# Window attention in fp32: another order of TensorE's groups of matmuls, with four instead of eight changes between whole-array and half-array work

**Profiler page.** One profiled execution on the slowest core, in us unless ns is written; L12 is line 12 of the kernel. 1 busy time (PEld: TensorE's weight loads), 2 busy tenths in 40 slices (PEclk: granted clock), 3 DMA queues, 4 the chain that ended last, 5 costly groups with the idle time before them and its releaser, 6 DMA issues. The chain is left out here.

```text
span 8718.5 us, 343377 instructions
## 1 busy us (share of the span) xinstructions
PE 7835.1 (90%) x115691; PEld 6526.6 (75%) x115691; DVE 6170.4 (71%) x11808; ACT 5828.4 (67%) x10835; POOL 5255.3 (60%) x4155
## 2 busy tenths in 40 slices
PE   7999999999999999999999999999997677777776
PEld 5877777777777777777777777777786566676665
DVE  6888887887888888788778787788886344444443
ACT  5666666666666666666666666666665777787776
POOL 4666666666666666666666666666665444555444
PEclk9999999999999999999999999999998888988888
DMA  4322222222222222222222222223233788888887
GB/s 124 82 77 77 77 78 74 76 77 76 76 77 78 77 77 77 74 78 76 76 74 77 75 78 75 76 74 78 77 78 96 164 186 178 182 179 183 183 187 152
DMA packets 1097641, 879.52 MB, mean 101 GB/s; under 512 B 958885, under 2 KB 981976, under 8 KB 1091844
## 3 DMA queue, kind: packets, MB, share of 16 engines
q1 hardware_dynamic: 1092868, 850.63, 40.6%
q0 software_dynamic: 3584, 13.69, 0.4%
HBM read 509.56 MB, written 355.49 MB: 99 GB/s over the span
## 5 line engine op out<-in xcount | busy, mean ns | idle before, releaser
L548 ACT ACTIVATE k_sb<-psum,b_keys 32x392 f32<-32x392 f32 x2048 | 1144.3, 581 | 1176.9 <-PE psum L936 1125.7
L1281 PE MATMUL psum<-z,band 128*64 128x112 f32 x24576 | 1409.9, 272 | 562.6 <-ACT z L1258 433.3
L1281 PEld LDWEIGHTS psum<-z,band 128*64 128x64 f32 x24576 | 1274.8, 144 | 697.6 <-ACT z L1258 561.0
L1258 ACT ACTIVATE z<-y_img,rows 128x116 f32<-128x116 f32 x3072 | 1483.1, 581 | 432.5 <-DMA y_img<-y_patch 328.0
L488 POOL TENSOR_TENSOR y_dev<-y_strip,pivot_row 112x672 f32<-112x672 f32 x480 | 772.8, 1610 | 1449.9 <-DVE y_strip L785 1449.9
L1290 POOL TENSOR_TENSOR y_img<-gated_z,y_img 128x464 f32<-128x464 f32 x512 | 954.4, 1888 | 1006.2 <-DVE gated_z L1311 1006.1
L456 POOL TENSOR_TENSOR t_sb<-t_sb,mx 113x441 f32<-113x441 f32 (+1 forms) x1536 | 1256.5, 844 | 344.9 <-DVE mx L754 344.8
L936 PE MATMUL psum<-k_sb,q_sb 96*49 96x147 f32 x16384 | 1360.6, 298 | 2.7 <-issue 2.0
L1311 DVE SCALAR_TENSOR_TENSOR gated_z<-psum,small,z 128x464 f32<-128x464 f32 x768 | 538.4, 701 | 1126.2 <-PE psum L1281 1124.9
L936 PEld LDWEIGHTS psum<-k_sb,q_sb 96*49 96x49 f32 x16384 | 992.7, 127 | 305.6 <-issue 294.6
L746 DVE TENSOR_TENSOR t_sb<-psum,bias_sb 113x441 f32<-113x441 f32 (+1 forms) x1536 | 855.8, 557 | 231.8 <-PE psum L936 230.1
(11 more groups left out here) (94 smaller groups left out, 12577.8 us busy)
## 6 DMA issues: line engine op xcount, KB each, us to landing
y_img<-y_patch SPq DMA_DIRECT2D x128, 1392.0 KB, 22.4
out<-y_img SPq DMA_DIRECT2D x512, 294.0 KB
xres<-in_x SPq DMA_DIRECT2D x485, 252.0 KB
xin<-in_x SPq DMA_DIRECT2D x470, 252.0 KB
y_patch<-y_strip SPq DMA_DIRECT2D x1152, 70.9 KB
y_patch<-y_strip SPq DMA_DIRECT2D x384, 73.5 KB
y_patch<-y_strip SPq DMA_DIRECT2D x288, 60.8 KB
xres<-in_x SPq DMA_DIRECT2D x485, 34.1 KB
```

Of the source, the lines that this page charges most:

```text
L548: nc.scalar.activation(dst, src, ACT.Identity, bias=shift).then_inc(k_evac[h][i], 1)
L1258: zz = nc.scalar.activation(z[g % 3][:, i, :], img[:, c, :], ACT.Identity, bias=rows[u][:, 2, c:c + 1], scale=rows[u][:, 1, c:c + 1])
L1281: mm = nc.tensor.matmul(conv_bank(g)[rows_, BLK * i + b0:BLK * i + b0 + OUTB], band[:, block, CG * g + i, rows_], z[g % 3][:, i, NWB * blo ...
```

**Old kernel.**

- median of 3 runs: 8734.3 us (8708.98 to 8743.65)
- the profiled execution's time, its span: 8720.33 us, 8718.5 us
- PE busy: 7835.1 us (90%)
- DVE busy: 6170.4 us (71%)
- ACT busy: 5828.4 us (67%)
- POOL busy: 5255.3 us (60%)
- granted PE clock, whole span: 0.935

**Task.**

```python
# layer 0, v = group_norm(x), rolled by (-3, -3), cut into windows of 49 tokens
qkv = (xw @ qkv_w + qkv_b).reshape(BnW, 49, 3, 3, 32).transpose(2, 0, 3, 1, 4)
q, k, v = (qkv[0] * scale, qkv[1], qkv[2])
attn = softmax(einsum('bhnd,bhmd->bhnm', q, k) + bias + mask)
out  = einsum('bhnm,bhmd->bhnd', attn, v) @ proj_w + proj_b
y    = x + rolled_back(out)
# layer 1, z = group_norm(y)
out  = y + (conv5x5_per_channel(z) * alpha + bias) * z + z
```

**Modification.** On PE the order within a step was: P2 | weighted values 1, scores 3, keys, scores 2, weighted values 2 | output transpose 1, queries, output transpose 2 | values | input transpose 1 | projection | P1, input transpose 2 | next scores 1 | (P2 of the next step). A bar is a change between whole-array and half-array work. It becomes: P2 | weighted values 1, scores 3, keys, scores 2, weighted values 2 | output transpose 1, queries, output transpose 2, input transpose 1 | values, projection, next scores 1 | P1, input transpose 2. In each image's second step the sums of y stand ahead of the output transposes. ACT evacuates the transposed input ahead of the exponentials, and DVE adds the bias to the next scores ahead of its part of the transposed input. No instruction of arithmetic is added or removed.

```diff
 # ACT, per step
+                    if ahead:
+                        evac_xT(t + NW + 1, ahead_of(n, j)[1], t + 2)
                     for i in range(NCH):
                         exponentials(t, i)
-                    if ahead:
-                        evac_xT(t + NW + 1, ahead_of(n, j)[1], t + 2)
 # DVE, per step
+                    if more:
+                        add_bias(t + 1, 0, 0 if last else kind_of(j + 1 if isinstance(j, int) else j))
                     if ahead:
                         move_xT(t + NW + 1, ahead_of(n, j)[1], t + 2)
-                    if more:
-                        add_bias(t + 1, 0, 0 if last else kind_of(j + 1 if isinstance(j, int) else j))
 # PE, per step
                     if end_near and ahead:
                         transpose_x_last(*ahead_of(n, j), t)
+                    if second:
+                        after(pe, bias_added[0], t)
+                        y_sums(n - 1)
                     if prev:
                         transpose_o(t - 1, 0)
                     if more:
@@
                     if prev:
                         transpose_o(t - 1, 1)
-                    if second:
-                        after(pe, bias_added[0], t)
-                        y_sums(n - 1)
                     if last:
                         after(pe, on_done[0], t, 1)
                         if more:
                             pivot_form(n + 1)
                         row_forms(n + 1)
-                    if more:
-                        if end_near and ahead:
-                            pe.wait_ge(x_stats, 2 * NW * (n + 2))
-                        values(t + 1)
                     if ahead:
                         if second:
                             pe.wait_ge(y_moments_done, 5 * n - 4)
                         if end_near:
                             pe.wait_ge(x_stats, 2 * NW * (n + 2))
                         transpose_x(*ahead_of(n, j), t, 0)
+                    if more:
+                        values(t + 1)
                     if end_near:
                         after(pe, on_done[0], t, 1)
                         group_means(n + 1)
@@
                     if end_near:
                         group_spreads(n + 1)
+                    if second and not ahead:
+                        pe.wait_ge(y_moments_done, 5 * n - 4)
+                    if more:
+                        scores(t + 1, 0, transposed + 1 if ahead else transposed)
+                    if end_near:
                         pe.wait_ge(agg_dve, 3 * (n + 2))
                     if last:
                         pe.wait_ge(rows_evac, n + 1)
@@
                     transpose_p(t, 0, 1)
                     if ahead:
                         transpose_x(*ahead_of(n, j), t, 1)
-                    if second and not ahead:
-                        pe.wait_ge(y_moments_done, 5 * n - 4)
-                    if more:
-                        scores(t + 1, 0, transposed + 1 if ahead else transposed)
```

**Predicted.** PE was taken to bound the first stage; 180 us saved over 512 steps, less 30 to 60 us of waits and a little at image ends, left about 135 us net, so 8600 us, range 8525 to 8700.

**Outcome.** The edit cost 0.67% of the run time.

| | before | changed |
|---|---|---|
| median | 8707.21 us (8 runs, 8685.22 to 8743.65) | 8771.05 us (8 runs, 8751.95 to 8807.78) |
| ratio | | 1.0067, 95% interval 1.0042 to 1.0093 |
| span of the profiled execution | 8718.5 us | 8750.2 us |
| PE busy | 7835.1 us (90%) | 7653.2 us (87%) |
| granted PE clock | 0.935 | 0.932 |

The change made the kernel slower by 0.67%, about 64 us by the medians. PE's busy time fell by 182 us all the same. The eight runs of the kernel before include the three of its page, whose median was 8734.3 us. The two profiled executions lie only 32 us apart, so what is read from the profiles shows about half of the loss.

A forecast was written before the change was run, and what follows sets the result against it.

The forecast's parts named there:

- PE sets the pace and is never idle inside a step: First stage: PE bounds a step of 11.69 us, from one first part of P's transposes to the next, without idling.
- The saving: PE's changes between whole-array and half-array groups: 0.35 us less per step, 180 us over 512 steps.
- The give-back: Small waits in some steps, late loads and image-boundary waits: 1 to 2 us per image, 30 to 60 us over 32.
- Late loads: Input's first transposes, some 1.5 us earlier in the step: PE may wait for the DMA; no size of its own.
- The sums of y: In an image's second step they may wait for POOL, and input transposes for their copies; no size of its own.
- The keys' input with 0.2 us to spare: ACT's normalised input, ready 2.80 us after P1, still fits keys at about 3.0; small waits in some steps.
- The strongest way to slower: ACT's chain for the keys or input's load late every step: 0.5 us each, 256 us, about 8810 us; slower 0.09.

**Why the prediction was wrong.**

The prediction was 8600 us, 135 us faster than the 8734 us then known, in a range of 8525 to 8700; the kernel became slower, 8771.05 against 8707.21 us, ratio 1.0067. The main cause: PE's steps did become 0.59 us shorter, but they ran into two things that do not follow PE, the loads of the input, which SyncE issues late from a full queue, and the sums of y, which had been moved to where GpSimd has not yet finished them. With SyncE's loads issued first, its border copies spread over the image and the sums of y put back, the changed kernel took 8547.48 us (ratio to before 0.9792). The old order with the same two edits to SyncE's queue took 8611.82 us (0.9871).

A calm step below is one in which PE waits for no load or statistic. An image's time is cut at the starts of the keys into columns 0 to 15, one for each column of windows. The columns are read from one profile of each kernel.

- **PE sets the pace and is never idle inside a step.** True of a calm step, not of an image. PE had 0.6 us an image of waits for loads in column 7 and 2.9 in column 15 already before, which is how a second limit close behind shows itself. When only the scores were moved, calm steps became 0.31 us shorter and the time stayed at 8704.17 us against 8711.55.
- **The saving, 0.35 us a step, 180 us.** The mechanism was right, the size too low: 0.59 us in a calm step, 0.15 for each of the four changes that went. The prediction took the cost from the group ahead of a change alone (0.14 and 0.09 us) and then cut it; the group behind a change became shorter too. P's second transposes, with weighted values behind them in both orders, took 0.69 us instead of 0.78 once no scores stood ahead of them. By the groups' neighbours a change costs about 0.10 us ahead of it and 0.04 to 0.09 behind it. The Trainium skill, page "TensorEngine Tiling (Array Packing)", section "Tiling Modes", says that changing the tiling mode drains the engine. The measured 0.15 us per change agrees with that in direction; no row shows the mode of a matmul.
- **The give-back, 1 to 2 us an image for late loads, the sums of y and small waits together.** This is the step that failed. If every column had gained 0.59 us, an image would have become 9.4 us shorter; it became 1.24 longer, so 10.7 us were given back. Columns 0 to 2 account for 4.2 of them, 7 and 11 for 4.3, column 15 for 0.7, columns 3 to 6 and 8 to 10 for 1.4. Longer waits ahead of the input transposes, the keys and the sums of y make 7.3 us of it (235 us over 32 images). Time at the lower clock, for which the prediction had no term, rose by 2.1 us, which is about 1 us lost as an estimate. The rest is not assigned; columns 0 to 2 took as long in the new order as in the old even with both limits relieved, so they may never have had the whole 0.59 to gain.
- **Late loads.** Named, but as a small term. PE's waits for loads rose from 114.4 to 245.5 us. A store of y that crosses a border of its patches is issued in two halves, 11.1 us of SyncE's time, and stood ahead of the load. Issuing the input's load first alone brought the change from ratio 1.0067 to 0.9982. The Trainium skill, page "DMA: Bandwidth & Descriptors", section "Anatomy of one DMA — SWDGE (gpsimd) path", says, of DMAs issued by GpSimd, that any semaphore wait happens on the issuing sequencer before dispatch. SyncE's rows agree for its own: ahead of the residual's load it waited 787.5 us in all for y, and what stands behind that wait in its list went out later.
- **The sums of y.** Named too, and too small. The wait for GpSimd is 1.3 us an image, 41 us more in all, and the sums then ran partly at the low clock, 3.2 us on average instead of 2.5. With them put back alone the ratio was 1.0019 instead of 1.0067; 2.7 of the 3.3 us an image that this freed at the image's start were lost again in columns 3 to 7, 1.5 of them to waits for loads.
- **The keys' input with 0.2 us to spare.** Right for the step that was read (ready 2.80 us after P's first transposes), which lies outside ScalarE's loop. In every second step of the loop ScalarE is 0.3 us idle first, in the kernel before too, and the input is ready only 3.2 us after. The new order wants it after about 2.9 us, so the keys wait, 64.3 us in all against 10.4.
- **The strongest way to slower** was a late keys' input or load in every step, 8810 us. The load was late in three columns of sixteen (7, 11 and 15), but by 1.5 to 4.3 us.

What stays open: how much of the low clock at the image's boundary is caused by the waits and how much goes with the sums of y themselves. Time at the low clock was 18.5 us an image before, 20.6 with the change and between 14.9 and 22.8 in the experiments, and it did not fall in step with the waits. With only the input transposes and the sums of y moved, the sums waited 38.8 us in all for GpSimd (7.0 before, 47.6 with the change), and yet took 2.6 us on average at a granted clock of 0.96, so a wait of nearly that length does not bring the low clock by itself.

**What to carry to other kernels.**

A step in which the busiest engine never idles shows what the engine could gain, not what the kernel will: look for the steps in which it does wait, however few, because whatever they wait for is the next limit and absorbs the gain. A DMA queue that one engine issues in order is such a limit; measure its issuing time in its heaviest steps (here 11.1 us with border copies and 14.9 with a split store, against a step of 11.1 to 11.7) and not by its share of the span. When two limits lie in series, taking one away shows little; only the run with both away, beside a control with the old order, tells what a change is worth.

**What the runs showed of the hardware.**

- In this kernel a change between a group of matmuls with more than 64 output rows and one with at most 64 cost 0.15 us of PE's time, about 0.10 on the group ahead of it and 0.04 to 0.09 on the group behind it. Between transposes and the queries, which both have more than 64, nothing shows: four output transposes behind the queries took 0.39 us and three input transposes between others 0.29, just under 0.10 each.
- SyncE's issuing did not follow the bytes. It took 0.81 us for a strided store of 70.9 KB (1.0 from start to start) and 0.80 for a store of 2.6 KB, but 0.32 to 0.35 for a load of 252 KB and 0.24 to 0.32 for a border copy. The six transfers of one column of y took 5.4 us.
- ScalarE stood idle for about 0.3 us ahead of the normalised input once per pass of a loop of two steps, and not in the steps outside the loop. The profile puts it down to VectorE's write of the transposed input, but the program asks there only for a count that was reached an image before. Calm columns of about 11.45 and 11.15 us alternate in the loop of the changed kernel, and outside it they are 11.10. That the loop itself causes it is argued and was not tested.
- 28 matmuls with 2 output columns (the sums of y) took 3.96 us in an image with the clock at 0.60 over them, against 2.46 us at 1.00.
